# Attention probabilities transposed by TensorE, ScalarE and GpSimd, or by a DMA between SBUF buffers as 16-bit integers

## The chip, the cores and the metric

One NeuronCore of a Trainium2 chip runs the whole kernel. The metric is the device time of one execution in microseconds (us), as the median of several runs. The engines are PE (TensorE), DVE (VectorE), ACT (ScalarE), POOL (GpSimd) and SP (SyncE, which here only issues DMAs); each runs its own list of instructions in order and waits for the others on semaphores.

## What is computed

The block is a layer norm, a cross attention with fake quantisation and a gated residual, then a second layer norm, a SiLU feed-forward whose three weight matrices are looked up in a table of 16 values, and a second gated residual. 1024 tokens of 256 channels attend to 1024 keys with 16 heads of 16 channels. Cut to the attention, which the change touches:

```python
q = (x @ Wq + bq).reshape(1, B * N, H, hd)          # B*N = 1024, H = 16, hd = 16
kv = (cond @ Wkv + bkv).reshape(1, -1, 2, H, hd)
k, v = kv[:, :, 0], kv[:, :, 1]
...
q = _fq_sym(q, axis=-1)                             # round(x/s)*s, s = max|x| / 127
k = _fq_sym(k, axis=-1)
v = _fq_sym(v, axis=2)                              # one scale for each channel of v
attn = softmax(q @ k^T)
attn = _fq_unsigned(attn, axis=-1)                  # round(p/s)*s, s = max p / 255
out = attn @ v
```

Divided by the row's largest, a row of probabilities becomes 255 * exp(score - max), rounded to an integer from 0 to 255. The kernel computes just that, and divides by the sum of the exponentials at the end.

## The kernel before

**Tiles and units.** The 1024 tokens are 8 tiles (NT) of 128 (P). Each tile has 16 heads, and one head of one tile is a unit `u = 16 t + h`, so there are 128 units. What one unit does, engine after engine:

- PE, `scores` (L946): two products of 128x512 in fp16 fill one of the two PSUM buffers `S[u % 2]` with the negated scores of 128 queries against 1024 keys.
- DVE, `max_unit` (L699): a pass over S takes the minimum of each row plus ln 255 into `ebias`.
- ACT, `exp_unit` (L422): the exponential of S with that bias is written as 8-bit integers into `p8[u % 2]`; its sum goes to `psum_of_exp`.
- PE, `transpose_p` (L960): four 8-bit integers are read as one fp32 word, so 128x1024 bytes are two fp32 transposes of 128x128 into the PSUM bank `PT`.
- ACT (L431), or for head 9 of the tiles from 2 on DVE (L706): the words are copied from `PT` to `p8T` in SBUF.
- POOL (L339): the 1024 bytes of each row are turned into bf16 in `probsT`, of which there are four (NB).
- PE, `times_v` (L973): eight products with 128x16 integers of v add up in bank `O`. It comes three units after the scores (LAG = 3).

In iteration u PE issues `scores(u + 1)`, `transpose_p(u - 1)`, `times_v(u - 3)` and the work that stands beside it: the projection of the next tile's queries and of the attention's output, and the feed-forward of the tile two behind (`gate_up`, L1032; `down`, L1044). Small tables say at which head each piece of side work stands (ON, OT, PROJ, X1, YT, NORM, GU, SILU and so on). For the same heads DVE does its side work after `max_unit`, ACT after the exponential. The layer norm's outputs and the normalised attention go through `PT` too, beside the transposes of p (L964).

**The lookup.** In units 0 to 28 each iteration also decodes one of 30 pieces of the weights: DVE marks where a table entry stands (`mark_places`, L669), PE multiplies the marks by the entries (L992, up to 60 products of 16 columns), ACT stores the weights (L446). The marks need the indices on all partitions, which come in three rounds, one for each matrix: POOL converts them to 16 bits, SP writes them to HBM (L240) and, when they have landed, reads them back eight times (L247), 344 KB each, into `spread`. The third round's reads wait for the first matrix's marks, since they reuse its buffer. After that SP only stores the tiles' results (L251).

**After the loop** (L1085) the last units' transposes and products with v are interleaved with the feed-forward of tile 6, and then the chain of tile 7 runs alone.

## Time and profile before

| | us |
|---|---|
| median of 3 runs | 379.8 |
| lowest, highest | 378.74, 381.66 |
| span of the profiled execution | 381.7 |

The profile is of one execution. Its page gives busy times of each engine and a picture of the span in 40 slices. The trace behind it can be asked for groups of instructions in a stretch of time, for single instructions in order, for who waited for whom, for the chain of work that ended last and for the DMAs. "Idle before" is idle time of the engine ahead of an instruction, put down to the one that released it. PEclk or the granted clock is TensorE's clock as a share of 2.4 GHz; 0.50 is its lower level, 1.2 GHz.

### The profile page before, as it was taken

The page shows a single profiled execution, that of the slowest core. Times are in us where ns is not written, and L with a number is a line of the kernel's source. Part 1 is how long each engine was busy: PE and PEld are TensorE (multiplying, and loading weights), DVE is VectorE, ACT ScalarE, POOL GpSimd, SP SyncE. Part 2 cuts the span into 40 slices and gives each one's busy share as a digit, 9 for nine tenths or more (in the row PEclk, how much of TensorE's full clock was granted, in tenths as well). Part 3 has the DMA queues.
Part 4 walks back from the last instruction along what each step waited for, and adds up shares of the span by engine and source line. Part 5 has one row for each costly group of instructions (what it writes and reads, how often), then busy time and mean ns, then how long its engine had stood idle before and what let it go on. Part 6 is the DMA issues. An engine that isn't in the chain of part 4 may idle for free.

```text
span 381.7 us, 10230 instructions
## 1 busy us (share of the span) xinstructions
PE 312.3 (82%) x4008; PEld 246.6 (65%) x4008; DVE 293.4 (77%) x633; ACT 253.9 (67%) x494; POOL 181.2 (47%) x210
## 2 busy tenths in 40 slices
PE   7766574679099999988979979878897998888887
PEld 7446453567088788766756757666675675666776
DVE  0899492559256799769998998998999899889563
ACT  1186332336145677689879979988987997998611
POOL 5121123239213338345845765674584576555400
PEclk9998758555555799559999999999999999999999
DMA  7799889729910000000000000000000000000000
GB/s 239 233 195 114 117 159 131 114 42 118 126 20 3 3 3 4 2 2 0 3 3 14 2 2 15 3 2 14 2 3 1 15 2 0 16 2 2 15 15 14
DMA packets 6767, 16.87 MB, mean 44 GB/s; under 512 B 1600, under 2 KB 5056, under 8 KB 6336
## 3 DMA queue, kind: packets, MB, share of 16 engines
q1 hardware_dynamic: 4768, 14.78, 23.2%
q10 hardware_dynamic: 1952, 1.44, 1.3%
q8 instruction: 32, 0.52, 0.6%
q14 instruction: 15, 0.12, 0.1%
HBM read 14.11 MB, written 2.11 MB: 42 GB/s over the span
## 4 chain that ended last, share of the span: by engine, by line
PE 49%; issue 16%; DVE 13%; DMA 11%; ACT 7%; SPq 1%; POOL 1%; ACTq 0%; DVEq 0%; POOLq 0%
PE S L946 12%; PE W L992 8%; DMA idx_dram<-idx 8%; PE W L1032 8%; PE PT L960 7%; DVE vTint L699 5%; PE O L973 4%; PE W L1044 4%; ACT p L422 4%; DMA idx_sb<-idx 3%; DVE hot L669 2%; PE W L889 2%; PE S L1032 2%; PE W L1013 2%; DVE yn L748 2%
## 5 line engine op out<-in xcount | busy, mean ns | idle before, releaser
L339 POOL TENSOR_SCALAR probsT<-p8T 128x1024 bf16<-128x1024 uint8 x128 | 133.7, 1046 | 138.6 <-ACT p8T L431 133.0
L699 DVE TENSOR_SCALAR_CACHE_REDUCE vTint<-S 128x1024 bf16<-128x1024 f32 x128 | 155.5, 1219 | 17.4 <-PE S L946 16.3
L422 ACT ACTIVATE p<-S,ebias 128x1024 uint8<-128x1024 f32 x128 | 143.2, 1119 | 26.2 <-DVE vTint L699 25.4
L946 PE MATMUL S<-keysT,queriesT 128*128 128x512 f16 x256 | 86.5, 423 | 12.5 <-ACT p L422 6.7
L431 ACT COPY p8T<-PT 128x512 uint16<-128x512 uint16 x122 | 71.3, 584 | 3.7 <-PE PT L964 2.8
L960 PEld LDWEIGHTS PT<-ident,p 128*128 128x128 f32 x256 | 35.8, 155 | 52.4 <-issue 29.3
L973 PEld LDWEIGHTS O<-vint,probsT 128*128 128x128 bf16 x1024 | 54.8, 118 | 18.3 <-issue 10.3
L960 PE MATMUL PT<-ident,p 128*128 128x128 f32 x256 | 55.9, 304 | 10.6 <-DVE yn L748 7.5
L669 DVE TENSOR_SCALAR hot<-spread,group_sb 128x1280 bf16<-128x1280 bf16 (+3 forms) x60 | 34.5, 615 | 38.7 <-PE W L992 33.4
L973 PE MATMUL O<-vint,probsT 128*128 128x16 bf16 x1024 | 53.1, 178 | 11.7 <-issue 9.6
L992 PE MATMUL W<-pickers,hot 128*128 128x16 bf16 (+1 forms) x1608 | 48.2, 173 | 12.2 <-issue 11.4
L992 PEld LDWEIGHTS W<-pickers,hot 128*128 128x128 bf16 (+1 forms) x1608 | 46.5, 103 | 14.4 <-issue 13.8
L1044 PE MATMUL W<-wd,hT 128*128 128x256 f32 x96 | 24.9, 387 | 6.2 <-DVE queriesT L633 5.6
L946 PEld LDWEIGHTS S<-keysT,queriesT 128*128 128x128 f16 x256 | 18.2, 99 | 16.6 <-ACT p L422 9.6
L1032 PE MATMUL W<-yT,wg 128*128 128x128 f32 x160 | 27.1, 292 | 0.5 <-ACT yT L459 0.5
L422 ACT ACTIVATION_READ_ACCUMULATOR p<-S,ebias 128x1 f32 x128 | 25.6, 200 | 0.0
L1032 PE MATMUL W<-yT,wu 128*128 128x128 f32 x160 | 24.5, 276 | 0.0
L1044 PEld LDWEIGHTS W<-wd,hT 128*128 128x128 f32 x96 | 16.6, 190 | 8.5 <-DVE queriesT L633 6.1
L1032 PEld LDWEIGHTS W<-yT,wg 128*128 128x128 f32 x160 | 21.6, 196 | 0.7 <-ACT yT L459 0.7
L1032 PEld LDWEIGHTS W<-yT,wu 128*128 128x128 f32 x160 | 21.3, 194 | 0.0
L446 ACT COPY wg<-W 128x160 f32<-128x160 f32 (+1 forms) x9 | 2.6, 286 | 22.0 <-PE W L992 21.7
L446 ACT COPY wu<-W 128x160 f32<-128x160 f32 (+1 forms) x9 | 2.6, 286 | 20.7 <-PE W L992 20.7
(130 smaller groups left out, 355.4 us busy)
## 6 DMA issues: line engine op xcount, KB each, us to landing
spread<-idx_dram SPq DMA_DIRECT2D x24, 344.0 KB, 14.0
idx_sb<-idx SPq DMA_DIRECT2D x3, 688.0 KB, 12.6
idx_dram<-idx SPq DMA_DIRECT2D x3, 344.0 KB, 22.7
ctxT_sb<-ctxT SPq DMA_DIRECT2D x2, 512.0 KB, 8.1
x_sb<-x SPq DMA_DIRECT2D x1, 1024.0 KB, 9.6
out<-x SPq DMA_DIRECT2D x8, 128.0 KB, 1.7
wkv_sb<-Wkv ACTq DMA_DIRECT2D x2, 256.0 KB, 6.9
wq_sb<-Wq ACTq DMA_DIRECT2D x1, 256.0 KB, 10.5
```

Of the source, the lines that this page charges most:

```text
L339: pool.tensor_scalar(probsT[u % NB][:, :, :, :].rearrange("p a b c -> p (a b c)"), p8T[u % NB][:, :].bitcast(u8), 1.0, 0.0, ALU.mult, ALU. ...
L422: nc.scalar.activation(p8[u % 2][:, :], S[u % 2][:, :], ACT.Exp, bias=ebias[u % 2][:, :], scale=-1.0, accum_out=psum_of_exp[t % 2][:, h:h ...
L431: nc.scalar.copy(p8T[u % NB][:, :].bitcast(u16), PT[:, 0:BLK * P].bitcast(u16)).then_inc(s["pT_stored"], 1)
L669: last = nc.vector.tensor_scalar(target, source, group_sb[:, v:v + 1], None, ALU.is_equal)
L699: nc.vector.tensor_scalar(unused[:, u % 2, :], S[u % 2][:, :], math.log(PMAX), None, ALU.add, ALU.min, accum_out=ebias[u % 2][:, :]).then_ ...
L748: nc.vector.tensor_scalar(yn[:, :], x1[p % 2][:, :], mv2[:, 0:1], rs[1][:, :], ALU.subtract, ALU.mult).then_inc(s["yn_ready"], 1)
L946: last = nc.tensor.matmul(S[u % 2][:, c * HALF:(c + 1) * HALF], queriesT[t % 2][:, h, :], keysT[:, h // 2, c * HALF:(c + 1) * HALF], start ...
L960: last = nc.tensor.transpose(PT[:, b * P:(b + 1) * P], p8[u % 2][:, b * P * PACK:(b + 1) * P * PACK].bitcast(fp32), ident[:, :])
L973: last = nc.tensor.matmul(O[:, h * D:(h + 1) * D], probsT[u % NB][:, i // PACK, :, i % PACK], vint[:, i, h * D:(h + 1) * D], start=(i == 0 ...
L992: last = nc.tensor.matmul(W[0][0:rows, col:col + IR], hot[i % HOTS][v][:, first:first + rows], pickers[:, v, e, :], start=(v == e == 0), s ...
L1032: last = nc.tensor.matmul(group_bank(p, g)[:, half + j * P:half + (j + 1) * P], w[:, k, c * P:(c + 1) * P], yT[:, k, :], start=(k == 0), s ...
L1044: last = nc.tensor.matmul(W[1][:, 0:C], hT[:, c * P:(c + 1) * P], wd[:, c, :], start=(c == 0), stop=(c == FCH - 1))
```

## The change

ACT writes the exponentials as 16-bit unsigned integers into one of four buffers `probs` (NPB = 4, of u16). SP issues one DMA for each unit, a transpose from SBUF to SBUF, from `probs` (128x1024) to `probsT` (128 x 8 x 128). PE reads `probsT` as fp16, where an integer n up to 255 is the subnormal number n * 2^-24, and multiplies it by v, which is now held as fp16 integers. The factor 2^24 (UNIT) goes into the scale of v that is applied to the attention's output. The transposes of p on PE, the copies of them on ACT and DVE and the conversion on POOL are gone. `times_v` comes four units after the scores (LAG = 4), and the side work that depends on it (ON, OT, PROJ, X1, NORM) moves one head later. SP's list now holds all 128 transposes between its index transfers and its stores; the third round's eight reads stand behind the transpose of unit 8.

```diff
-    PACK = 4
-    BLK = KEYS // (P * PACK)
+    BLK = KEYS // P
+    UNIT = 2.0 ** 24
...
+    NPB = 4
...
-    LAG = 3
+    LAG = 4
...
-        QP, QBIAS, QMAX_AT, QSCALE, QINV = 1, 4, 4, 6, 7
+        QP, QBIAS, QMAX_AT, QSCALE, QINV = 1, 3, 4, 6, 7
...
-        ON, OT, PROJ, X1, YT = 3, 4, 5, 6, 14
+        ON, OT, PROJ, X1, YT = 4, 5, 6, 7, 14
...
+            for u in range(NT * H):
+
+                sp.wait_ge(s["probs_ready"], u + 1)
+                if u >= NB:
+                    sp.wait_ge(s["pv_ready"], u - NB + 1)
+                sp.dma_start_transpose(probsT[u % NB][:, :, :], probs[u % NPB][:, :]).then_inc(probsT_landed[u % NB], 16)
+                if u == SPREAD_LAST:
+                    sp.wait_ge(s["hot_ready"], len([q for q in PIECES if q[0] == 0]))
+                    spread_indices(2)
+                t, h = divmod(u, H)
+                if t >= 3 and h == STORE:
+                    store(t - 3)
...
-                pool.wait_ge(s["pT_stored"], u + 1)
-                if u >= NB:
-                    pool.wait_ge(s["pv_ready"], u - NB + 1)
-                pool.tensor_scalar(probsT[u % NB][:, :, :, :].rearrange("p a b c -> p (a b c)"),
-                                   p8T[u % NB][:, :].bitcast(u8), 1.0, 0.0, ALU.mult, ALU.add).then_inc(s["probsT_ready"], 1)
...
-                if u >= 2:
-                    act.wait_ge(s["pT_ready"], u - 1)
-                nc.scalar.activation(p8[u % 2][:, :], S[u % 2][:, :], ACT.Exp, bias=ebias[u % 2][:, :], scale=-1.0,
+                if u >= NPB:
+                    act.wait_ge(probsT_landed[(u - NPB) % NB], 16 * ((u - NPB) // NB + 1))
+                nc.scalar.activation(probs[u % NPB][:, :], S[u % 2][:, :], ACT.Exp, bias=ebias[u % 2][:, :], scale=-1.0,
...
-                pe.wait_ge(s["probsT_ready"], u + 1)
+                pe.wait_ge(probsT_landed[u % NB], 16 * (u // NB + 1))
...
-                for i in range(BLK * PACK):
-                    last = nc.tensor.matmul(O[:, h * D:(h + 1) * D], probsT[u % NB][:, i // PACK, :, i % PACK],
-                                            vint[:, i, h * D:(h + 1) * D], start=(i == 0), stop=(i == BLK * PACK - 1))
+                for i in range(BLK):
+                    last = nc.tensor.matmul(O[:, h * D:(h + 1) * D], probsT[u % NB][:, i, :].bitcast(fp16),
+                                            vint[:, i, h * D:(h + 1) * D], start=(i == 0), stop=(i == BLK - 1))
...
+            pool.wait_ge(s["v_step"], 4)
+            pool.tensor_scalar(vscale[:, :], vscale[:, :], UNIT, 1.0, ALU.mult, ALU.mult).then_inc(s["vscale_ready"], 1)
```

PE's list before, around heads 3 to 5 of one of the middle tiles; S is the scores, PT the transposes (from p and from the normalised output onorm), O the products with v, W the side work.

```order
L946 MATMUL S<-keysT,queriesT 128x512 x2
L960 MATMUL PT<-ident,p_0 128x128 x2
L973 MATMUL O<-vint,probsT 128x16 x8
L946 MATMUL S<-keysT,queriesT 128x512 x2
L960 MATMUL PT<-ident,p_1 128x128 x2
L964 MATMUL PT<-ident,onorm 128x128 x2
L973 MATMUL O<-vint,probsT 128x16 x8
L946 MATMUL S<-keysT,queriesT 128x512 x2
L960 MATMUL PT<-ident,p_0 128x128 x2
L1013 MATMUL W<-wp_sb,oT 128x256 x2
L973 MATMUL O<-vint,probsT 128x16 x8
```

The same stretch of PE's list with the change, from head 4 to head 6.

```order
L933 MATMUL S<-keysT,queriesT 128x512 x2
L960 MATMUL O<-vint,probsT 128x16 x8
L933 MATMUL S<-keysT,queriesT 128x512 x2
L943 MATMUL PT<-ident,onorm 128x128 x2
L960 MATMUL O<-vint,probsT 128x16 x8
L933 MATMUL S<-keysT,queriesT 128x512 x2
L960 MATMUL O<-vint,probsT 128x16 x8
L991 MATMUL W<-wp_sb,oT 128x256 x2
```

The pair of fp32 transposes in every iteration is gone; the transposes of onorm and the projection stand one head later, and the projection now comes behind the product with v.

SP's list before, from the write of the first matrix's indices on, with what it waits for.

```order
L240 DMA idx_dram<-idx 128x1376
L247 DMA spread<-idx_dram 16x11008 [waits kept1]
L247 DMA spread<-idx_dram 16x11008 x7
L240 DMA idx_dram<-idx 128x1376 [waits idx16_ready]
L247 DMA spread<-idx_dram 16x11008 [waits hot_ready,kept2]
L247 DMA spread<-idx_dram 16x11008 x7
L251 DMA out<-x_0 128x256 [waits res_ready]
```

SP's list with the change, the same place.

```order
L246 DMA idx_dram<-idx 128x1376
L239 DMA spread<-idx_dram 16x11008 [waits kept1]
L239 DMA spread<-idx_dram 16x11008 x7
L246 DMA idx_dram<-idx 128x1376 [waits idx16_ready]
L262 DMA_TRANSPOSE probsT<-probs 128x8x128 [waits probs_ready,kept2]
L262 DMA_TRANSPOSE probsT<-probs 128x8x128 [waits probs_ready] x3
L262 DMA_TRANSPOSE probsT<-probs 128x8x128 [waits pv_ready,probs_ready] x5
L239 DMA spread<-idx_dram 16x11008 [waits hot_ready]
L239 DMA spread<-idx_dram 16x11008 x7
L262 DMA_TRANSPOSE probsT<-probs 128x8x128 [waits pv_ready,probs_ready] x41
L255 DMA out<-x_0 128x256 [waits res_ready]
```

The first transpose stands behind the wait for the third write of indices (kept2), and the tenth behind the third round's eight reads, in one queue.

## Rows read from the trace of the kernel before

**Rows 1.** The page, part 1: busy us, share of the span, instructions.

```profile
PE 312.3 (82%) x4008; PEld 246.6 (65%) x4008; DVE 293.4 (77%) x633; ACT 253.9 (67%) x494; POOL 181.2 (47%) x210
```

**Rows 2.** Busy time by stage: start:end, length, engines, clock, DMA share, GB/s.

```profile
core 0: us, PE busy (x) PEld busy (x) DVE busy (x) ACT busy (x) POOL busy (x), PEclk, DMA share, GB/s
...
96.00:106.00 10.00, 0.36 (x12) 0.33 (x11) 1.37 (x3) 0.65 (x3) 2.14 (x2) 0.50 1.08 129
106.00:129.00 23.00, 23.00 (x493) 19.16 (x491) 15.77 (x28) 13.61 (x29) 6.55 (x7) 0.50 0.03 5
...
128.50:160.40 31.90, 30.95 (x711) 26.17 (x710) 28.57 (x66) 21.70 (x48) 16.04 (x19) 0.87 0.01 3
160.40:192.39 31.99, 28.85 (x280) 21.52 (x278) 26.04 (x56) 27.00 (x53) 19.84 (x23) 0.85 0.00 1
192.39:224.26 31.87, 27.78 (x272) 21.26 (x272) 28.88 (x64) 28.06 (x55) 20.28 (x23) 1.00 0.02 5
```

**Rows 3.** Groups by line in two middle tiles: count, busy us, mean ns, idle before.

```profile
L699 DVE TENSOR_SCALAR_CACHE_REDUCE vTint<-S 128x1024 bf16<-128x1024 f32 x32 | 38.9, 1220 | 4.2 <-PE S L946 3.9
L752 DVE SCALAR_TENSOR_TENSOR nt<-rs,vare 128x1 f32<-128x1 f32 x6 | 3.3, 552 | 0.0
...
L748 DVE TENSOR_SCALAR yn<-x,mv,rs 128x256 f32<-128x256 f32 x2 | 1.8, 884 | 0.0
...
L706 DVE COPY p8T<-PT 128x256 uint32<-128x256 uint32 x2 | 0.8, 424 | 1.1 <-PE PT L960 1.1
...
L431 ACT COPY p8T<-PT 128x512 uint16<-128x512 uint16 x30 | 17.6, 585 | 0.6 <-PE PT L964 0.6
...
L960 PE MATMUL PT<-ident,p 128*128 128x128 f32 x64 | 12.7, 280 | 3.1 <-DVE yn L748 2.2 <-ACT p8T L431 0.9
```

**Rows 4.** Two DVE lines, whole span: shortest/median/longest ns.

```profile
L752 DVE SCALAR_TENSOR_TENSOR nt<-rs,vare x24: 209/220/756, 151.6 to 368.8; 128x1 f32<-128x1 f32 x24
...
L748 DVE TENSOR_SCALAR yn<-x,mv,rs x8: 413/884/1132, 163.3 to 369.4; 128x256 f32<-128x256 f32 x8
```

**Rows 5.** In order of time, from 248.8 us: one unit's scores, minimum, exponential.

```profile
248.87 0.60 PE L946 MATMUL S<-keysT,queriesT 128*128 128x512 f16 x2 [0.41 <-ACT p L422]
...
249.69 1.22 DVE L699 TENSOR_SCALAR_CACHE_REDUCE vTint<-S 128x1024 bf16<-128x1024 f32 x1
...
250.95 1.11 ACT L422 ACTIVATE p<-S,ebias 128x1024 uint8<-128x1024 f32 x1
...
251.96 0.19 ACT L422 ACTIVATION_READ_ACCUMULATOR p<-S,ebias 128x1 f32 x1
```

**Rows 6.** The chain that ended last, in order of time, up to 108 us.

```profile
16.87 5.32 DMA idx_dram<-idx
...
79.70 0.87 PE S L946 x2
...
82.84 0.87 PE S L946 x2
...
96.04 9.64 issue
...
107.68 0.87 PE S L946 x2
```

**Rows 7.** PE and SP's queue in order of time, first tile.

```profile
54.79 0.43 SPq L240 DMA_DIRECT2D idx_dram<-idx  x1
...
80.36 0.63 PE L960 MATMUL PT<-ident,p 128*128 128x128 f32 x2
80.79 0.45 PE L973 MATMUL O<-vint,probsT 128*128 128x16 bf16 x8
...
84.07 4.21 SPq L247 DMA_DIRECT2D spread<-idx_dram  x8
```

**Rows 8.** DMA issues by line: count, KB each, median us to landing.

```profile
idx_dram<-idx SPq DMA_DIRECT2D x3, 344.0 KB, 22.7
...
out<-x SPq DMA_DIRECT2D x8, 128.0 KB, 1.7
```

More of the change, by code:

```diff
@@ L151, in gated_cross_attention_and_lut_ffn @@
         ebias = [sb(f"ebias{i}", [P, 1], fp32) for i in range(2)]
-        p8 = [sb(f"p8_{i}", [P, KEYS], u8) for i in range(2)]
-        p8T = [sb(f"p8T{i}", [P, BLK * P], u32) for i in range(NB)]
-        probsT = [sb(f"probsT{i}", [P, BLK, P, PACK], bf16) for i in range(NB)]
+        probs = [sb(f"probs{i}", [P, KEYS], u16) for i in range(NPB)]
+        probsT = [sb(f"probsT{i}", [P, BLK, P], u16) for i in range(NB)]
         S = [pb(f"S{i}", [P, KEYS], fp32) for i in range(2)]
@@ L172, in gated_cross_attention_and_lut_ffn @@
         s = {n: sem(n) for n in names}
+        probsT_landed = [sem(f"probsT_landed{i}") for i in range(NB)]
         in_ctx = [sem(f"in_ctx{c}") for c in range(2)]
@@ L234, in _, with spread_indices @@
                              lut[g:g + 1, :].broadcast_to([IR, VP])).then_inc(s["in_entry"], 16)
+            def spread_indices(m):
+                for v in range(VG):
+                    sp.dma_start(spread[m % 2][v * IR:(v + 1) * IR, :], idx_dram[m, :, :]).then_inc(in_spread[m], 16)
             for m in range(MATS):
@@ L967, in times_v, with transpose_y @@
+            def transpose_y(p):
+                pe.wait_ge(s["yn_ready"], p + 1)
+                pe.wait_ge(s["oT_stored"], 2 * (p + 1))
+                for k in range(CC):
+                    last = nc.tensor.transpose(PT[:, C + k * P:C + (k + 1) * P], yn[:, k * P:(k + 1) * P], ident[:, :])
+                last.then_inc(s["rowsT_ready"], 1)
             def times_v(u):
                 t, h = divmod(u, H)
-                pe.wait_ge(s["probsT_ready"], u + 1)
+                pe.wait_ge(probsT_landed[u % NB], 16 * (u // NB + 1))
@@ L1086, in _ @@
             gate_up(last_tile - 1, 0)
[L1087 removed]
+            times_v(NT * H - 4)
+            gate_up(last_tile - 1, 1)
             times_v(NT * H - 3)
[L1089 removed]
+            gate_up(last_tile - 1, 2)
             times_v(NT * H - 2)
[L1091 removed]
+            gate_up(last_tile - 1, 3)
             times_v(NT * H - 1)
[L1093 to L1102 removed]
+            transpose_o(last_tile)
             gate_up(last_tile - 1, 4)
```

117 lines of the change are left out of this document (33 added, 84 removed).

## The prediction

> **What bounds the kernel now.** I read the page's busy times first, then the stages, then the groups of lines in the middle tiles, and last the order of time of one unit. The page alone says little: PE is busy for 82% of the span, DVE for 77%, and no engine stands out [rows 1]. By stages it is clearer. From tile 2 on each tile of 16 units takes 31.9 us, 1.99 us a unit; in it DVE is busy for 28.88, ACT for 28.06, PE for 27.78 and POOL for 20.28 [rows 2]. Three engines are near full at once and each now and then waits for another, so no single cut is worth its whole length. The two buffers S give a second limit: one unit's scores start at 248.87, its minimum at 249.69, its exponential at 250.95, and the accumulator's read ends at 252.15 [rows 5]. That is 3.3 us, of which 0.22 us is DVE being late after the scores (0.60 long, so ready at 249.47). Without lateness the ring takes about 3.1 us, with small handoffs 3.4 at most, for two units, so 1.7 us a unit or 27.2 a tile. Tile 1 (128.5 to 160.4) still has the decoding, and PE is busy there for 30.95 of 31.90 us. In tile 0 PE runs at 1.2 GHz (clock 0.50) and is the bound: 23.00 busy of 23.00 us from 106 to 129 [rows 2], with 3.14 us from one unit's scores (79.70) to the next (82.84) [rows 6]. A wait put down to issue, from 96.04 to 105.68 [rows 6], falls into the third round's index reads, issued from 84.07 on [rows 7], while the DMA engines are full at 129 GB/s [rows 2]: PE stands still for 9.64 us with nothing to wait for in the program.
>
> **What the change removes.** On PE, two fp32 transposes a unit. At 2.4 GHz a pair takes about 0.41 us, 6.5 us a tile (12.7 us busy in two tiles) [rows 3]; at 1.2 GHz it is 0.43 us from its start to that of the products with v (80.36 to 80.79) [rows 7]. On ACT, the copy of 0.585 us, 15 times a tile, 8.8 us [rows 3], which leaves ACT 19 us a tile. On DVE, the copy for head 9, 0.42 us, and the wait of 0.55 ahead of it [rows 3]. On POOL nearly all of its work.
>
> POOL's absence should also shorten DVE. L752, a 128x1 operation, takes 209 ns at best and 220 in the median [rows 4], but 552 on average in the middle tiles, six times in two tiles; L748 takes 884 there and 413 at best [rows 3, 4]. I take these as DVE waiting while POOL works on SBUF, and expect (552-220)*3 + (884-413) = 1.5 us a tile back. That is inferred, so it is worth a rival below. DVE's busy time per tile then becomes 28.9-0.4-1.5 = 27.0 us. The products with v keep their count (8 a unit) and size; two-byte weights as before, at no change. The vscale operation is one 128x2 operation in POOL's idle time: nothing. The one-head shift of the side work keeps every distance but that to the tile's end, where tables have room: nothing in the loop.
>
> **What it adds.** One SBUF-to-SBUF transpose of 256 KB a unit, never seen in this trace. The lower bound of its pace is what SP needs to issue a DMA, 0.53 us (4.21 for 8) [rows 7]. The upper is the first write of indices, 344 KB in 5.32 us [rows 6], so 4.0 us for 256 KB, though another load shared that time. Between them, at 129 GB/s of the full index reads [rows 2], 256 KB take 2.0 us. The nearest single transfer is a store from SBUF, 128 KB landed 1.7 us after issue [rows 8], most of it latency; I take a pace of 1.0 to 1.5 us and a landing after 2.5 to 3 us. The slack is large: with LAG 4, exponential u ends about 1.6 iterations after PE's iteration u begins, and the product is due in iteration u+4, 2.4 units or 4.5 us later; the exponential u+4, which reuses the buffer, is due 5.9 us later. So the transfer is covered as long as its pace is under 1.8 us and its landing under 4.5. If that cover fails, the pace is the period of everything.
>
> Here the Trainium skill speaks both ways. "VectorE: DVE Perf Modes", section on the three transpose paths, gives a DMA transpose of 128x128 in bf16 1309 ns against 390 on TensorE, and advises TensorE where PSUM will do. "Advanced Engine Details and Errata", on the X-bar transpose, says such DMAs on trn2 are as fast as regular ones, 350 to 400 GB/s. An estimate by the second page is 0.7 us plus latency for 256 KB, hidden; an estimate by the first, block by block, is eight times 1.3, so 10.5 us a unit and a kernel beyond 1400 us. No row here shows a transpose, so the trace can't decide between them.
>
> **The sum, against the span of 381.7.**
>
> Middle tiles, t = 2 to 7: DVE's 27.0 busy plus the 3.0 us in which it idles now (31.88-28.88) would be 30.0; the waits for PE (3.9 us in two tiles [rows 3]) should halve as PE loses 6.5 us of work, so 29.0. That is 2.9 less a tile, 17 us for six. The floor by the ring is 27.2 (28 us for six), the other end 30.5 (8 us).
>
> Tile 1: PE falls from 30.95 to 24.5, DVE's 28.57 rules, with less of POOL in its way: 2.5 us.
>
> Tile 0: each iteration loses 0.43 us of PE. But SP's queue has two new obstacles. The third write of indices is issued at 54.79 and lands 22.7 us later [rows 7, 8], at 77.5. Only then does SP issue the first transpose; it lands at 80, the exponential of unit 4 waits for it, and the scores due at 79.70 come at about 81.6: 1.9 us lost. Then the third round's eight reads go out behind transpose 8, at about 91 instead of 84.07, and keep the engines full for 22 us as they do now (84 to 106), to 113. Transpose 9 is queued behind them and lands at about 114.5; exponential 13 and the product of unit 9, with all PE work behind it, wait for that. Before, PE stood in the same flood from 96.04 to 105.68 and started unit 12's scores at 107.68. With the change it gets 3 units further before it stops, and restarts 9 us later. At 3.1 us a unit that cancels. Counting 0.43 us for the some seven iterations outside the stalls, less 1.9: a gain of 1.
>
> The end: the last unit's way to its product is now issue plus landing, 3 us, for a transpose, a copy and a conversion of about the same length, interleaved with the feed-forward: 0.
>
> 381.7 - 17 - 2.5 - 1 = 361.2 for the profiled execution, 20.5 less. The median of the runs, 379.8, is 1.9 below the profiled span, so 359.3; I say 360.
>
> **Rivals.**
>
> *A. DVE gets nothing back from POOL* (12%). If L752 and L748 keep their lengths, DVE stays at 28.5 of a tile, and with 1.9 of waits a tile takes 30.4 or more: 9 us for six tiles, 1.5 for tile 1, 1 for tile 0. Time 369. For it: DVE is the busiest engine already [rows 2].
>
> *B. Transfer pace equals the present unit, about 2.0 us* (10%). The full queue's 129 GB/s is just that [rows 2]. Tiles stay near 31.9, tile 0 a little longer: 380, within 1%.
>
> *C. The transfer is the bound* (18%), the one on the other side. Place: SP's queue, or the 16 DMA engines. All 128 transposes pass there one behind the other, from 77.5 on, plus 22 us of index reads, and 20 us of tail behind the last product: 77.5 + 22 + 20 + 128c. It decides from c = 2.05 us on, where this is 382. At 2.3 us it gives 414, at 4.0 us 631. One form of it, 3 of the 18%, is that the eight 128x128 blocks of a unit are handled one by one like DMAs of their own: at the 0.53 us that SP needs for each [rows 7] they take 4.2 us a unit, so 657 us in all. The advice for TensorE in the Trainium skill's "VectorE: DVE Perf Modes", three transpose paths, points to this form. Against C as a whole: store and load rows are faster than 2 us for such a size, unless the engines are full.
>
> *D. PE is left at 1.2 GHz* (5%), since it works less. For it: the clock is at 0.50 in all of tile 0. Against a large loss: tile 2 ran at 0.85 on average, with PE slowed for part of it, in 31.99 us, no longer than the others [rows 2]. With the transposes gone a slow PE costs at most the gain: 372.
>
> The forecast itself has 55%, range 350 to 370. Faster by over 1%, which is about what a measurement here can tell from no change, is the forecast, A and D with a little taken off for what tile 0 may lose: 0.69. Within 1%: B and that remainder, 0.13. Slower: C, 0.18. The range reaches down to the ring's floor, 350, and up through B and the mild part of C, to 400; the rest of C, 12%, is left out.
>
> **What would show it.** Right: transposes land under 4.5 us after issue in the middle tiles; tiles of 28 to 30 us with DVE busy for over 90%; L752 near 220 ns; PE's wait in tile 0 moved to about 103 to 114 and put down to a DMA. Wrong: PE's products with v or ACT's exponentials waiting for `probsT` in every tile (B, C), a granted clock of 0.5 in the middle tiles (D), L752 still at 550 ns (A). A transfer whose pace or landing is larger than taken here is the most likely way for the prediction to fail, and PE's stop of tile 0 the next.

## The result, and the profile after

Before ran in 378.98 us (median of 20 runs, 376.31 to 383.37), the changed kernel in 381.94 (20 runs, 377.97 to 384.31), on the same chip. The ratio is 1.0063, with a 95% interval of 1.0034 to 1.0092: within 1%, and rather a little slower. The forecast was 360 us. The two profiled executions have spans of 381.7 and 380.4 us and so differ by 1.3 us the other way: the one of the kernel before is a long one (on record, executions of it with spans of 381.6 to 381.9 took 383.3 to 383.7 us, 4 to 5 above its median), while that of the changed kernel, 382.19 us, lies at its median. So what follows uses them for places and sizes, not for the sign.

The engines did get rid of the work. The page of the changed kernel, busy times, and the main queue of DMAs from its part 3 (packets, MB, share of 16 engines):

```profile
PE 288.9 (76%) x3752; PEld 220.0 (58%) x3752; DVE 272.4 (72%) x627; ACT 198.4 (52%) x372; POOL 48.9 (13%) x83
...
q1 hardware_dynamic: 139936, 48.35, 72.9%
```

Against [rows 1] PE has lost 23 us, DVE 21, ACT 55 and POOL 132, and the span 1. Nothing took their place: no engine is above 76%. So the time that the engines gave up went into waits, and the stages say where. Busy time by stage (start:end, length, engines, clock, DMA share, GB/s), the end of tile 0 and three stretches of one tile's length in the middle:

```profile
106.00:129.00 23.00, 9.64 (x254) 7.37 (x254) 6.39 (x12) 4.39 (x9) 0.00 (x0) 0.50 1.11 129
...
216.28:247.23 30.95, 25.05 (x242) 18.70 (x241) 26.54 (x62) 21.34 (x40) 3.75 (x8) 0.94 0.78 146
247.23:278.08 30.85, 24.94 (x241) 18.65 (x241) 26.54 (x62) 21.35 (x40) 3.76 (x8) 0.94 0.66 142
278.08:309.21 31.13, 25.24 (x242) 18.55 (x241) 26.54 (x62) 21.34 (x40) 3.76 (x8) 0.94 0.76 141
```

A middle tile takes 31.0 us instead of 31.9 [rows 2], with DVE busy for 2.3 us less than before. DVE's idle time has grown, from 3.0 to 4.4 us a tile. From 106 to 129 PE was busy for 23.00 of 23 us before; now for 9.64, under full DMA engines.

The start of the minimum (DVE) of some units, in us of each profiled span, shows how the balance comes about:

| unit | before | after | after minus before |
|---|---|---|---|
| 0 | 50.56 | 51.61 | +1.1 |
| 6 | 80.67 | 84.41 | +3.7 |
| 12 | 108.65 | 99.77 | -8.9 |
| 16 (tile 1) | 122.00 | 127.59 | +5.6 |
| 32 (tile 2) | 166.79 | 169.23 | +2.4 |
| 112 (tile 7) | 327.40 | 326.12 | -1.3 |
| 127 | 355.96 | 353.87 | -2.1 |
| end | 381.7 | 380.4 | -1.3 |

Tile 0 costs 5.6 us (1.1 of it already there at unit 0), tile 1 gives 3.2 back, tiles 2 to 7 together 4.5, and the end costs 0.8. These are differences of two single executions.

**The middle tiles.** Groups in the two tiles from 216.28 to 278.08 (count, busy us, mean ns, idle before and its releasers):

```profile
L697 DVE TENSOR_SCALAR_CACHE_REDUCE vTint<-S 128x1024 f16<-128x1024 f32 x32 | 39.1, 1222 | 6.1 <-PE S L933 5.4
L438 ACT ACTIVATE probs<-S,ebias 128x1024 uint16<-128x1024 f32 x33 | 36.8, 1114 | 13.9 <-DVE vTint L697 13.9
L933 PE MATMUL S<-keysT,queriesT 128*128 128x512 f16 x64 | 19.2, 382 | 8.2 <-ACT probs L438 8.0
...
L471 ACT ACTIVATE hT<-W 128x256 f32<-128x256 f32 x6 | 2.3, 380 | 6.0 <-PE W L1010 6.0
L744 DVE SCALAR_TENSOR_TENSOR nt<-rs,vare 128x1 f32<-128x1 f32 x6 | 1.3, 215 | 0.0
...
L740 DVE TENSOR_SCALAR yn<-x,mv,rs 128x256 f32<-128x256 f32 x2 | 0.8, 410 | 0.0
```

Read it as a circle: DVE's minimum waits for PE's scores (5.4 us in the two tiles, 3.9 before [rows 3]), PE's scores wait for ACT's exponential to leave a buffer S (8.0), ACT's exponential waits for DVE's minimum (13.9). All three engines have slack and all three wait, each for the next. L744 and L740 are the L752 and L748 of [rows 3], down from 552 and 884 ns to 215 and 410. No row here names the transfer.

Nor does the transfer's own row show trouble here. All transposes of the changed kernel: duration of the issue on SP's queue, shortest, median, longest ns; then issue to landing:

```profile
L262 SPq DMA_TRANSPOSE probsT<-probs x128: 1231/1233/14927, 78.6 to 356.7; - x128
...
DMA to landing us min/median/max: 2.7/2.8/22.8
```

Half of them land within 2.8 us, as taken. The longest, 22.8, belongs to tile 0.

The fall of the clock in the middle tiles is new. TensorE before was granted 2.4 GHz in the whole tile of [rows 2] from 192.39; now each middle tile has a stretch at 1.2. Around the projection of one tile's output, near 245 us, windows by stage, then two rows in order of time:

```profile
243.00:244.60 1.60, 0.52 (x12) 0.42 (x11) 1.60 (x4) 1.34 (x3) 0.00 (x0) 1.00 0.93 209
244.60:248.00 3.40, 3.40 (x19) 2.80 (x20) 2.39 (x8) 2.69 (x6) 1.18 (x3) 0.58 0.84 128
...
248.00:270.00 22.00, 18.60 (x191) 14.17 (x189) 18.85 (x44) 14.58 (x26) 2.57 (x5) 0.99 0.56 127
```

```profile
244.52 0.60 PE L933 MATMUL S<-keysT,queriesT 128*128 128x512 f16 x2 [1.08 <-ACT probs L438]
...
245.18 2.05 PE L991 MATMUL W<-wp_sb,oT 128*128 128x256 f32 x4
```

PE is busy for only 0.52 of 1.60 us, waits 1.08 for ACT, and the granted clock goes to its lower level for 3.4 us. The four products of the projection (L991) that begin in it take 2.05 us. The same happens once in each tile from 233 on (the clock falls at 245, 276, 307 and 337 us).

**Tile 0.** SP's queue in order of time:

```profile
55.79 0.43 SPq L246 DMA_DIRECT2D idx_dram<-idx  x1
78.60 16.23 SPq L262 DMA_TRANSPOSE probsT<-probs  x9
94.88 3.82 SPq L239 DMA_DIRECT2D spread<-idx_dram  x8
98.80 30.59 SPq L262 DMA_TRANSPOSE probsT<-probs  x7
```

And PE's rows after its stops (in brackets what it waited for):

```profile
81.46 0.38 PE L960 MATMUL O<-vint,probsT 128*128 128x16 f16 x8 [6.72 <-DMA probsT<-probs]
...
102.78 0.24 PE L979 MATMUL W<-pickers,hot 128*128 128x16 bf16 x4
113.70 1.66 PE L979 MATMUL W<-pickers,hot 128*128 128x16 bf16 x56 [10.67 <-issue]
115.21 1.01 PE L933 MATMUL S<-keysT,queriesT 128*128 128x512 f16 x2
121.68 0.38 PE L960 MATMUL O<-vint,probsT 128*128 128x16 f16 x8 [5.45 <-DMA probsT<-probs]
```

The first transpose lands at 81.4, and PE has waited 6.72 us for it. The third round's reads go out at 94.88, the transpose of unit 9 right behind them at 98.80. It lands 22.8 us later, at 121.6. In between PE stops at 103.0 within a run of 60 products, for 10.67 us put down to issue as in the kernel before, resumes at 113.70, and meets the second wait soon after: two stops one behind the other.

### The profile page after: what moved, and what is told of

Read it like the earlier page. It is cut to its first block, busy times and chain, and to the rows that moved or that the text cites. A ratio compares the mean times of both kernels' runs of the same rounds, so it can differ in the third digit from the quotient of the medians.

```text
span 380.4 us, 9359 instructions
## 1 busy us (share of the span) xinstructions
PE 288.9 (76%) x3752; PEld 220.0 (58%) x3752; DVE 272.4 (72%) x627; ACT 198.4 (52%) x372; POOL 48.9 (13%) x83
## 4 chain that ended last, share of the span: by engine, by line
PE 39%; DMA 25%; DVE 17%; issue 13%; ACT 3%; SPq 2%; POOL 0%; DVEq 0%; ACTq 0%
DMA idx_dram<-idx 14%; PE S L933 10%; DVE vTint L697 10%; PE W L1010 8%; DMA probsT<-probs 8%; PE W L979 7%; PE W L991 4%; DMA idx_sb<-idx 3%; PE O L960 3%; PE W L1022 2%; ACT probs L438 2%; SPq L239 2%; PE W L877 2%; PE S L1010 1%; PE PT L951 1%
## 5 line engine op out<-in xcount | busy, mean ns | idle before, releaser
L438 ACT ACTIVATE probs<-S,ebias 128x1024 uint16<-128x1024 f32 x128 | 142.7, 1115 | 67.1 <-DVE vTint L697 52.4
L697 DVE TENSOR_SCALAR_CACHE_REDUCE vTint<-S 128x1024 f16<-128x1024 f32 x128 | 156.3, 1221 | 25.2 <-PE S L933 23.3
L933 PE MATMUL S<-keysT,queriesT 128*128 128x512 f16 x256 | 91.0, 442 | 30.7 <-ACT probs L438 24.4
L960 PEld LDWEIGHTS O<-vint,probsT 128*128 128x128 f16 x1024 | 46.3, 100 | 50.2 <-issue 17.7
L960 PE MATMUL O<-vint,probsT 128*128 128x16 f16 x1024 | 45.9, 172 | 16.5 <-DMA probsT<-probs 12.9
L1010 PEld LDWEIGHTS W<-yT,wg 128*128 128x128 f32 x160 | 26.1, 218 | 7.1 <-DVE hT L760 3.1
L1022 PE MATMUL W<-wd,hT 128*128 128x256 f32 x96 | 25.5, 393 | 3.8 <-DVE queriesT L631 3.2
L438 ACT ACTIVATION_READ_ACCUMULATOR probs<-S,ebias 128x1 f32 x128 | 25.0, 196 | 0.0
L471 ACT ACTIVATE hT<-W 128x256 f32<-128x256 f32 x20 | 7.6, 381 | 21.6 <-PE W L1010 21.6
L991 PE MATMUL W<-wp_sb,oT 128*128 128x256 f32 x32 | 14.6, 603 | 0.0
L757 DVE SCALAR_TENSOR_TENSOR hT<-hT,W 128x256 f32<-128x256 f32 x20 | 8.2, 409 | 4.8 <-ACT hT L471 4.8
## 6 DMA issues: line engine op xcount, KB each, us to landing
idx_dram<-idx SPq DMA_DIRECT2D x3, 344.0 KB, 22.8
```

The source lines that it names most:

```text
L438: nc.scalar.activation(probs[u % NPB][:, :], S[u % 2][:, :], ACT.Exp, bias=ebias[u % 2][:, :], scale=-1.0, accum_out=psum_of_exp[t % 2][:, ...
L697: nc.vector.tensor_scalar(unused[:, u % 2, :], S[u % 2][:, :], math.log(PMAX), None, ALU.add, ALU.min, accum_out=ebias[u % 2][:, :]).then_ ...
L757: nc.vector.scalar_tensor_tensor(h, h, 1.0, group_bank(p, g)[:, 0:FB * P], ALU.add, ALU.mult).then_inc(s["silu_step"], 1)
L933: last = nc.tensor.matmul(S[u % 2][:, c * HALF:(c + 1) * HALF], queriesT[t % 2][:, h, :], keysT[:, h // 2, c * HALF:(c + 1) * HALF], start ...
L960: last = nc.tensor.matmul(O[:, h * D:(h + 1) * D], probsT[u % NB][:, i, :].bitcast(fp16), vint[:, i, h * D:(h + 1) * D], start=(i == 0), s ...
L991: last = nc.tensor.matmul(W[1][:, 0:C], oT[:, k, :], wp_sb[:, k, :], start=(k == 0), stop=(k == CC - 1))
```

## Experiments

**Theory.** The transfer is hidden in the middle tiles. What remained there is (a) the circle of scores, minimum and exponential over two buffers S, with DVE's side work in it, and (b) the stretch at 1.2 GHz that PE's new idle time brings. In tile 0, (c) transposes stand in one queue with 2.75 MB of index reads and come late. **Rivals.** The transposes' traffic slows the middle tiles (DMA share 0.66 to 0.78, none before); the pace of a transfer is near the period of a unit; PE's issue stop alone, and not the transposes, makes tile 0 long. The unit starts below are those of the minimum on DVE.

### Only four transposes

```diff
-                sp.dma_start_transpose(probsT[u % NB][:, :, :], probs[u % NPB][:, :]).then_inc(probsT_landed[u % NB], 16)
+                if u < NB:
+                    sp.dma_start_transpose(probsT[u % NB][:, :, :], probs[u % NPB][:, :]).then_inc(probsT_landed[u % NB], 16)
...
-                pe.wait_ge(probsT_landed[u % NB], 16 * (u // NB + 1))
+                pe.wait_ge(probsT_landed[u % NB], 16)
```

ACT's wait is cut down in the same way. This kernel leaves the later transposes out: its products with v use the first four units' probabilities all the time.

> The changed kernel, in which SP issues only the transposes of units 0 to 3; PE then multiplies the same four buffers again and again, so the attention's output is that of wrong probabilities, and no DMA but the index reads and the stores is in flight after unit 3. Theory R (ring): the middle tiles of the changed kernel take 31 us because scores, minimum and exponential pass through two PSUM buffers with DVE's and ACT's side work in between, and the DMA has no part in it; tiles stay at 30.5 to 31.0 us, and only tile 0 gains: the wait for the queue behind the index reads (8 us at 114 to 122) goes, so 372 to 375 us. Theory D (DMA): landing or contention of the transposes sets the middle tiles; then they fall to 28 to 29 us and the time to 357 to 362.

375.14 us against 379.46 of before on that chip, ratio 0.985 (0.976 to 0.993). One middle tile by stage:

```profile
228.78:259.56 30.78, 24.87 (x246) 18.59 (x243) 26.53 (x62) 21.34 (x40) 3.76 (x7) 0.94 0.02 6
```

DMA share 0.02 instead of 0.78, and the tile is as long as with all transposes, with the same busy times and clock. The traffic has no part in the length of the middle tiles. Unit 16 starts at 123.56 instead of 127.59: the queued transposes cost tile 0 4.0 us. The end, from the minimum of unit 127 on, takes 25.7 us, as in the kernel before, where the changed kernel takes 26.5 and PE waits 0.7 us for the last transpose. The issue stop stays, before the same product as in the changed kernel (56 left of 60):

```profile
113.98 1.67 PE L980 MATMUL W<-pickers,hot 128*128 128x16 bf16 x56 [10.23 <-issue]
```

### Index traffic on POOL's queue

```diff
+            def spread_indices(m):
+                for v in range(VG):
+                    pool.dma_start(spread[m % 2][v * IR:(v + 1) * IR, :], idx_dram[m, :, :]).then_inc(in_spread[m], 16)
...
+            pool.wait_ge(kept[1], 16)
+            spread_indices(1)
...
+                if u == SPREAD_LAST:
+                    pool.wait_ge(kept[2], 16)
+                    pool.wait_ge(s["hot_ready"], len([q for q in PIECES if q[0] == 0]))
+                    spread_indices(2)
```

The third write goes to POOL too, and SP keeps round 1 and the transposes.

> The changed kernel with the second and third round's index reads and the third round's write issued by POOL, in a queue of their own, so that no transpose stands behind them in SP's queue and the first one does not wait for the third write. Theory Q (order in the queue): the waits of 7 us at 74 to 81 and of 8 us at 114 to 122 come from the order in SP's queue; both shrink to under 3 us, unit 16 starts 6 to 8 us earlier, 373 to 376 us. Theory E (engines): the 16 DMA engines are full until the reads are done, and the transposes add 1.5 us each to their work whatever the queue; then at most 2 to 3 us are gained, 379 us. In both PE's stop put down to issue (10.7 us) stays.

387.05 us, ratio 1.020 (1.013 to 1.027): slower. Unit 16 starts at 132.85. PE's stops from 70 us on:

```profile
74.34 0.57 PE L984 MATMUL W<-pickers,hot 128*128 128x16 bf16 x15 [7.66 <-issue]
86.30 0.70 PE L984 MATMUL W<-pickers,hot 128*128 128x16 bf16 x20 [6.80 <-issue]
114.50 1.66 PE L984 MATMUL W<-pickers,hot 128*128 128x16 bf16 x56 [7.96 <-issue]
129.56 0.59 PE L938 MATMUL S<-keysT,queriesT 128*128 128x512 f16 x1 [10.29 <-issue]
```

The wait of 6.72 us for the first transpose is gone, but a stop for issue of 6.80 stands nearly in its place. Beside the last stop ACT waits for a transpose all the same, as its row shows:

```profile
129.96 1.11 ACT L443 ACTIVATE probs<-S,ebias 128x1024 uint16<-128x1024 f32 x1 [10.80 <-DMA probsT<-probs]
```

That the order in SP's queue is the cost is refuted: with the reads in another queue PE still stops for issue, and a transpose still lands late. The Trainium skill says as much: "DMA: Bandwidth & Descriptors", section "Issuing engines are not separate DMA queues", has DMAs of all issuers run on the same 16 engines and interleave; the waits of 10.29 and 10.80 us here agree.

The total of this run is no clean price, for the edit does one thing more. POOL's issuing (52.97 to 57.86) now stands ahead of its memsets of the weights, for which ACT, and PE behind it, wait:

```profile
58.61 0.29 ACT L459 COPY wg<-W 128x160 f32<-128x160 f32 x1 [5.63 <-POOL wu L313]
```

Unit 3 starts 3.9 us later than in the changed kernel (65.90, 61.99), and unit 16 is 5.3 us late, so only 1.4 us of that comes after unit 3.

### Each transpose twice

```diff
                sp.dma_start_transpose(probsT[u % NB][:, :, :], probs[u % NPB][:, :]).then_inc(probsT_landed[u % NB], 16)
+                if u >= NB:
+                    sp.wait_ge(extra_landed[u % NB], 16 * (u // NB))
+                sp.dma_start_transpose(ctxT_sb[:, :, :].rearrange("p a b -> p (a b)").bitcast(u16)[:, u % NB * KEYS:(u % NB + 1) * KEYS].rearrange("p (a b) -> p a b", a=BLK), vint[:, 0:4, :].rearrange("p a b -> p (a b)").bitcast(u16)).then_inc(extra_landed[u % NB], 16)
```

The second one, of the same size, writes a buffer that is no longer used.

> The changed kernel with a second transpose of the same size behind each one, from a constant tile to a tile that nobody reads. If one transpose occupies the queue for 1.2 us (what SP takes to issue one), two take 2.5 us, and the middle tiles become 40 us; if for 1.5 us, 48 us; if for under 0.95, tiles stay at 31 us. Theory R expects a tile of 32 times the pace and no other wait; 430 to 500 us in all.

500.97 us, ratio 1.319 (1.306 to 1.331). A middle tile, and who waits in it:

```profile
233.16:278.85 45.69, 31.55 (x240) 20.58 (x240) 26.97 (x62) 21.46 (x39) 3.76 (x7) 0.78 0.97 186
```

```profile
ACT probs L442 <- DMA probsT<-probs: 23.6, 16, 3.7
```

Now the transfer is the bound: share 0.97, and every exponential of the tile waits for a landing. 45.69 us for 32 transposes are 1.43 us each. With one a unit, at 1.94 us a unit, the engines keep up: the pace is 0.5 us under the period.

### PE kept busy

```diff
+                    if t >= 2 and 4 <= h <= 6:
+                        keep_warm(O[:, C:HALF], 8)
                     if not first:
                         beside(t, h)
```

Eight products of 128x128 into an unused half of bank O, at three heads of each tile from 2 on.

> The changed kernel with 8 small products (128 columns, into unused columns of bank O) on PE after the products with v at heads 4, 5 and 6 of the tiles from 2 on, where PE stands idle before its clock falls. If the fall of the clock to 1.2 GHz for 3.4 us in each middle tile costs what its slowed products show (the projection of the output takes 1.91 us there and 0.87 at full clock, and the gate products behind it 0.6 us more), tiles go from 31.0 to 29.5 us and the time falls by 6 to 9 us. If the fall lies in slack, tiles stay within 0.4 us of 31.0 us, and the clock alone goes up from 0.94 to 1.00.

373.35 us, ratio 0.981 (0.973 to 0.988).

```profile
233.35:262.97 29.62, 24.50 (x270) 18.45 (x266) 26.54 (x62) 21.33 (x40) 3.76 (x7) 1.00 0.83 148
```

More work on PE, and the tile is 1.3 us shorter: clock 1.00, DVE and ACT as busy as without. All tiles from 233 to 322 us take 29.6. DVE's idle time is now 3.08 us a tile, what it was before the change (3.0), and of it the minimum's wait for PE's scores is 3.9 us in two tiles, also as before:

```profile
L697 DVE TENSOR_SCALAR_CACHE_REDUCE vTint<-S 128x1024 f16<-128x1024 f32 x33 | 40.3, 1221 | 4.8 <-PE S L933 3.9
```

So the tile with the clock kept is shorter than before the change by just what DVE's work lost, 2.3 us.

### The exponential of half a row

On top of the filled version, ACT takes 512 of the 1024 columns from tile 2 on:

```diff
+                part = slice(0, KEYS if t < 2 else HALF)
-                nc.scalar.activation(probs[u % NPB][:, :], S[u % 2][:, :], ACT.Exp, bias=ebias[u % 2][:, :], scale=-1.0,
+                nc.scalar.activation(probs[u % NPB][:, part], S[u % 2][:, part], ACT.Exp, bias=ebias[u % 2][:, :], scale=-1.0,
```

> The kernel with PE filled, in which ACT takes the exponential of only 512 of the 1024 columns from tile 2 on, so that part of the computation is left out; DVE's and PE's work is unchanged. Theory R (the middle tiles are set by the ring of scores, minimum and exponential over two buffers, 3.3 us for two units, plus the side work in it): the exponential falls by about 0.5 us in each turn of the ring, and a tile goes from 29.6 us to 27.0 to 27.8, where DVE's 26.5 us of work stop it. Theory S (DVE alone sets them, by how its side work is placed): tiles stay at 29.0 to 29.6 us.

368.96 us, ratio 0.970 (0.961 to 0.979).

```profile
228.78:257.48 28.70, 24.25 (x266) 18.39 (x265) 26.25 (x63) 14.85 (x40) 3.75 (x7) 1.00 0.82 152
```

The tile falls by 0.92 us, between the two theories. ACT's busy time fell by 6.5 us a tile, and ACT already idled for a quarter of it; so the length of one exponential counts, not ACT's load. Yet it doesn't count in full (0.4 us less in each of 16 exponentials gave 0.92): DVE's 26.25 us and its side work lie in the same circle. That they are the reason was argued, not isolated.

### Two query steps one head earlier

On top of the filled version, DVE's bias and maximum of the next queries each move one head earlier, so that the maximum leaves the head where the attention's output is normalised:

```diff
-        QP, QBIAS, QMAX_AT, QSCALE, QINV = 1, 3, 4, 6, 7
+        QP, QBIAS, QMAX_AT, QSCALE, QINV = 1, 2, 3, 6, 7
```

> The kernel with PE filled, with DVE's first two steps for the next tile's queries at heads 2 and 3 and not at 3 and 4, so that head 4 has 0.67 us of side work on DVE and not 1.08. Theory R expects 0.3 to 0.5 us less a tile, 29.2 us, since side work of more than the ring's slack of 0.4 us in one head delays it; theory S (only DVE's total counts) expects 29.6 us, unchanged.

373.59 us, ratio 0.983 (0.977 to 0.988); the runs don't tell it from the filled version alone. The tile does: 29.30 us in both of two tiles, 0.32 less.

```profile
229.58:258.88 29.30, 24.58 (x270) 18.47 (x267) 26.47 (x62) 21.34 (x40) 3.74 (x7) 1.00 0.83 149
```

### The third round's reads after unit 6

```diff
-        SPREAD_LAST = 8
+        SPREAD_LAST = 6
```

> The changed kernel with the third round's eight index reads behind the transpose of unit 6 and not of unit 8. If the loss in tile 0 comes from these reads ending late (they were issued at 94.9 us, and at 84.1 in the kernel before), they are issued at about 89.5 us, transpose 7 is then held in place of transpose 9 and the wait ends 5 us earlier, so units from 16 on start 4 to 5 us earlier: 377 us. If the DMA engines' total work in tile 0 sets its end whatever the order, less than 1.5 us is gained.

384.94 us, ratio 1.013 (1.009 to 1.017): slower by 1.3%. Unit 16 starts at 131.19, 3.6 us later than in the changed kernel. SP's reads, and the long stop of PE:

```profile
89.83 3.99 SPq L239 DMA_DIRECT2D spread<-idx_dram  x8
```

```profile
119.45 0.38 PE L960 MATMUL O<-vint,probsT 128*128 128x16 f16 x8 [13.91 <-DMA probsT<-probs]
```

The reads start 5 us earlier, but the transpose behind them, issued at 93.93, lands 25.5 us later, at 119.4: only 2.2 us before the one of the changed kernel. And it is the transpose of unit 7, not of unit 9, so two more units stand behind it.

### The first transposes not held back

The wait for the third write's landing (kept2) moves from ahead of the first transpose to ahead of the third round's reads:

```diff
-                sp.wait_ge(kept[m], 16)
                 if m < 2:
+                    sp.wait_ge(kept[m], 16)
                     spread_indices(m)
...
                 if u == SPREAD_LAST:
+                    sp.wait_ge(kept[2], 16)
```

> The changed kernel in which SP waits for the third write of indices only ahead of the third round's reads, and not ahead of the first transpose. If the order in the queue alone held the first transposes (they stand behind 2.75 MB of reads and the write in any case), the first one lands at 78.6 to 80 us and not at 81.4: 1.5 to 2.5 us are gained in tile 0, 379.5 us. If the explicit wait was what held them, they land before 75 us and 5 to 6 us are gained.

380.74 us against 380.43, ratio 1.004 (0.999 to 1.008): no gain. SP issues the first transpose 21 us earlier, and it lands only 0.9 us earlier:

```profile
57.09 38.07 SPq L262 DMA_TRANSPOSE probsT<-probs  x9
```

```profile
80.53 0.38 PE L961 MATMUL O<-vint,probsT 128*128 128x16 f16 x8 [5.03 <-DMA probsT<-probs]
```

The semaphore was not what held it. Issued at 57.09, behind the second round's reads, it takes 23.4 us.

### The reads one behind each transpose

```diff
                 if u == SPREAD_LAST:
                     sp.wait_ge(s["hot_ready"], len([q for q in PIECES if q[0] == 0]))
-                    spread_indices(2)
+                if SPREAD_LAST <= u < SPREAD_LAST + VG:
+                    spread_indices(2, [u - SPREAD_LAST])
```

with SPREAD_LAST = 7, so that reads and transposes of units 7 to 14 take turns.

> The changed kernel in which the third round's eight index reads go out one at a time, each behind the transpose of one of the units 7 to 14. Theory Q (what hurts is that a transpose and PE's stream stand behind 2.75 MB at once): a read takes 2.7 us of the engines and a transpose 1.44, so units 8 to 15 come every 4.2 us where PE alone needs 2.7; that is 12 us of waits in place of the present 10.7 + 8.0, so 5 to 7 us less, 375 us, and PE's stop put down to issue at 103 to 114 us is gone or under 3 us. If the engines' total work sets it, the end of tile 0 stays within 2 us of the changed kernel's: 380 us.

379.47 us against 380.88, ratio 1.000 (0.995 to 1.005). No transpose lands late and unit 16 starts at 121.04, 6.5 us earlier than in the changed kernel. But the last read goes out at 119.90 and lands 8.7 us later, the decoding waits for it, and unit 17 starts at 129.41:

```profile
119.90 8.69 DMA spread<-idx_dram
```

Unit 18 is 1.1 us ahead of the changed kernel, unit 32 2.2 us. Most of the wait only changed its name, which is the second of the two theories.

### Combinations

The filled version with the query steps early, and ACT's tanh with gate products and SiLU steps of the third group (TANH, GU, SILU) one to two heads later:

```diff
-        GU = (0, 2, 6, 7, 9, 10)
+        GU = (0, 2, 6, 7, 10, 11)
...
-        TANH = (3, 7, 10)
+        TANH = (3, 8, 12)
...
-        SILU = (5, 6, 8, 9, 11, 14)
+        SILU = (5, 6, 9, 10, 13, 14)
```

> The kernel with PE filled and the query steps early, and besides with the second and third group's tanh on ACT at heads 8 and 12 and not at 7 and 10, so that ACT doesn't stand before it for PE's gate products (0.9 us a tile there), with the work that follows moved one to two heads later. If these waits of ACT delay the ring, tiles go from 29.3 to 28.6 to 29.0 us; if they lie in its slack, 29.2 to 29.4.

377.87 us, ratio 0.992 (0.987 to 0.997), where the filled version with the query steps early had 0.983 (0.977 to 0.988). Two tiles by stage:

```profile
230.98:261.25 30.27, 25.90 (x270) 19.60 (x266) 26.40 (x62) 21.35 (x40) 3.75 (x7) 0.94 0.78 145
261.25:290.19 28.94, 24.33 (x270) 18.49 (x266) 26.45 (x63) 21.25 (x40) 3.75 (x7) 1.00 0.83 151
```

These two tiles are the cleanest price of the clock: one program, one execution, and 1.3 us between a tile in which the clock falls (at 250.6 us) and one in which it doesn't. The new order is better by 0.36 us where the clock stays up, but the clock falls in three of four tiles. In both tiles shown PE waits alike for ACT at the heads from which its work was moved, for 0.86 and then 1.16 us:

```profile
249.62 0.60 PE L933 MATMUL S<-keysT,queriesT 128*128 128x512 f16 x2 [1.16 <-ACT probs L438]
...
279.90 0.60 PE L933 MATMUL S<-keysT,queriesT 128*128 128x512 f16 x2 [1.16 <-ACT probs L438]
```

So the wait alone doesn't decide whether the clock falls, and what does is open. In this version the order could not be had without the loss.

The filled version, the query steps early and the reads one by one, together:

> PE filled, the query steps early, and the index reads one at a time together. If the three act apart, 29.3 us a middle tile (1.7 less than the changed kernel's, 10 us over six) and what the reads alone bring: 366 to 370 us if that is 5 us, 371 to 374 if it is nothing.

370.27 us (369.44 to 371.45) against 380.88, ratio 0.977 (0.968 to 0.986), between what was expected if the reads bring 5 us and if they bring nothing. Its middle tile:

```profile
227.93:257.23 29.30, 24.58 (x270) 18.45 (x266) 26.47 (x63) 21.36 (x40) 3.76 (x7) 1.00 0.81 149
```

With two reads behind each of four transposes instead:

```diff
-                if SPREAD_LAST <= u < SPREAD_LAST + VG:
-                    spread_indices(2, [u - SPREAD_LAST])
+                if SPREAD_LAST <= u < SPREAD_LAST + VG // 2:
+                    spread_indices(2, [2 * (u - SPREAD_LAST), 2 * (u - SPREAD_LAST) + 1])
```

> The edits of the filled, earlier and one-by-one version together, with the third round's eight index reads issued two behind each of the transposes of units 7 to 10 instead of one behind each of units 7 to 14. In the one-by-one version the last read was issued at 119.6 us and DVE waited 8.5 us for the reads to land; in pairs the last is issued at about 100 and lands about 22 later, 122. Theory Q (the lateness of the last read costs tile 0): unit 18 starts at about 129.5 instead of 132.4, total 367 to 368. Theory F (the engines are full in any order, so only the place of the wait changes): a transpose among the pairs lands 10 us or more late, unit 18 stays at 132 to 134, total 370 to 372. In both, tiles of 29.3 us at a granted clock of 1.00 from tile 3 on.

372.5 us (368.18 to 375.58) against 381.18, ratio 0.973 (0.967 to 0.980). PE stands still for issue, 6.4 us until 111.60 and then 8.7 us in one piece, and unit 18 starts at 133.00 (132.42 one by one):

```profile
125.02 0.58 PE L934 MATMUL S<-keysT,queriesT 128*128 128x512 f16 x1 [8.65 <-issue]
```

That is the time and the start that theory F expected, though the wait is PE's for issue and not for a late transpose. The intervals of the two versions overlap, so they can't be told apart. Both are 2.3 to 2.7% faster than the kernel before. In tile 0 these orders of the queue moved the wait to another place and hardly changed its length.

## Why the prediction failed

**Middle tiles: predicted 29.0 us, measured 31.0, so 4.5 us for six tiles instead of 17** (tile 2 gave next to nothing: 33.0 us from unit 32 to 48 in both, at a clock of 0.95 before and 0.83 after). The step that failed is "the waits for PE (3.9 us in two tiles [rows 3]) should halve as PE loses 6.5 us of work, so 29.0". They rose to 5.4. PE's busy time fell by only 2.8 us a tile, from 27.8 to 25.0, part of its gain being lost to the lower clock. The part ahead of it held: DVE busy 26.5 (27.0 predicted), L752 215 ns (220), L748 410 (413); ACT fell to 21.3 and not to the 19 predicted, which entered no sum. But DVE's idle time rose from 3.0 to 4.4 us a tile. Two causes, with their sizes:

- Of the 2.0 us missed, 1.3 to 1.4 are the granted clock (filled version, 31.0 to 29.6; 30.27 against 28.94 within one execution of the version with the tanh moved). I had this as rival D with 5%, and argued that a tile at 0.85 took no longer [rows 2]. The stretch there, 160.40 to 192.39, is not tile 2, as the starts of the minima show: from unit 32 to unit 48 it goes from 166.79 to 199.82. By its own bounds the tile with a slow clock in it was 1.2 us longer than the next, with DVE as busy (first row tile 2, second tile 3 of the kernel before). And I counted only PE's load, not that the projection, the product the residual waits for, would be the one that is slow.

```profile
166.79:199.82 33.03, 28.87 (x274) 22.45 (x275) 28.95 (x63) 28.78 (x55) 20.72 (x24) 0.95 0.01 2
199.82:231.69 31.87, 27.79 (x274) 21.27 (x273) 28.87 (x63) 28.07 (x55) 20.28 (x24) 1.00 0.02 5
```

- The rest, 0.6, is a forecast fall of the waits by 1.0 us that did not come at all (3.08 us of idle in the filled version, 3.0 before; the minimum's wait for PE 3.9 us in two tiles in both), against 0.5 that DVE's work fell further than forecast. PE's scores wait for ACT (8.0 us in two tiles, 6.5 in the filled version, 1.7 before), so PE's freed time turned into its own wait and not into earlier scores. The ring that I had as a floor of 27.2, and DVE's load of 26.5, are not two bounds of which the larger holds: the half exponential (0.92) and the query steps (0.32) both shorten the tile, so both parts act. That they add up where side work stands between two minima fits this, but was argued.

**Tile 1: predicted -2.5, measured -3.2** between units 16 and 32. Right in size, but the stretch that I read as tile 1 (128.5 to 160.4) was not the tile either: its units take 44.8 us before, at a clock of 0.77, and 41.6 after, at 0.62.

**Tile 0: predicted -1, measured +5.6**, of which 1.1 at unit 0 already. The first transpose landed at 81.4 (80 predicted) and unit 6 was 3.7 late, 2.7 without the start (1.9 predicted): right in kind. The step that failed is "With the change it gets 3 units further before it stops, and restarts 9 us later. At 3.1 us a unit that cancels." It did get further (unit 12 8.9 us earlier), but the reads went out at 94.9, not 91, the transpose behind them landed at 121.6, not 114.5, and the issue stop did not go away: it came first, and the transpose's wait after it. I had taken one wait in the place of the other. Without the late transposes (four only) unit 16 is 4.0 us earlier.

**The end: predicted 0, measured +0.8.** PE waits 0.7 us for the last transpose, and with four transposes only the end is as long as before (25.7 us), so a landing of 2.8 us was longer there than the way it replaced.

The sum with these sizes is +5.6 - 3.2 - 4.5 + 0.8 = -1.3 for the profiled execution, its own difference; the medians differ by +3.0. The gap of 4.3 us is about what the traced execution of the kernel before lies above its median. Its clock is at 2.4 GHz from 170 us to the end of the loop and its tiles there are equal within 0.1 us, so the 4.3 us were probably lost before that, and what the change typically loses in tiles 0 to 2 is more than the table shows. No trace here settles it.

**Rivals.** A: refuted, DVE got back the 1.5 us that were forecast, though no run took away POOL's work alone. The Trainium skill's "SBUF — State Buffer", section "SBUF: two separate sides", has DVE and GpSimd share one port pair that one of them holds for a whole instruction; the 552 ns that became 215 agree with it. B: refuted, the pace is 1.43 us; its total, within 1%, came true by luck, out of a late transpose in tile 0 and a slower clock. C: refuted, for it needs a pace of 2.05 us or more. D: its mechanism was there, at 1.3 us a tile, so up to 8 over six tiles; its 372 had allowed 12. The form of C to which the advice in the Trainium skill's "VectorE: DVE Perf Modes" pointed, 4.2 us a unit, is 2.8 us above the measured pace. Nor does the rule of the Trainium skill's "Advanced Engine Details and Errata", section "X-Bar Transpose (TRN2)", hold here: an estimate by its 350 to 400 GB/s is 0.7 us for 256 KB, and the doubled kernel shows 1.43, so 183 GB/s. The measured pace is inside the 1.0 to 1.5 that the prediction took from rows.

## To carry to other kernels

Where several engines wait for each other in a ring, work taken from an engine that already waits there can simply lengthen its wait; credit what the busiest engine loses, and then look at what the freed engine's idle time does to its clock. A transfer that is hidden in the steady state can still be late where other transfers fill the engines; there its landing counts from the end of that flood, whoever issues it, and a stop that is already there doesn't cancel against the new one unless both wait for the same thing.

## What the hardware showed

- A transpose by DMA from SBUF to SBUF, 128x1024 of 16 bits, lands 2.8 us after its issue, takes 1.23 us of SP's queue to issue, and comes every 1.43 us when one follows the other. Behind eight reads of 344 KB it lands 22.8 us after its issue, and 25.5 in the version with earlier reads.
- 24 products of 128x128 more per tile on PE made the tile 1.3 us shorter, because the granted clock stayed at 2.4 GHz.
- The long stops put down to issue stand at few places of PE's program: with 56 of 60 products left in the changed kernel (until 113.70 us, 10.67 long), with four transposes (113.98, 10.23), with POOL's queue (114.50, 7.96), with the first transposes not held (111.41, 7.57) and with the reads one by one (107.62, 5.06); with the reads after unit 6 at an earlier one, 35 left (103.58, 6.41). Time and length differ, and all fall into the index reads. The page of the changed kernel has a queue of kind instruction:

```profile
q8 instruction: 29, 0.48, 0.6%
```

```profile
q1 hardware_dynamic: 29, 0.33, 135.5%
q8 instruction: 1, 0.02, 5.9%
```

  It is the same at the other stops in the third round's reads: the packet ends at 103.93 in the kernel before (PE resumes at 105.68), at 111.97 with four transposes (113.98), at 112.53 and 128.07 with POOL's queue (114.50, 129.56), at 109.53 with the first transposes not held (111.41), at 102.05 with the reads after unit 6 (103.58), at 106.01 and 115.99 with the reads one by one (107.62, 117.75), at 109.93 and 123.68 with the pairs (111.60, 125.02). So each of these stops ends 1.3 to 2.0 us after such a packet. "Runtime: NRT & Kernel Launch" of the Trainium skill, section "Instruction fetch mechanics", has engines refill their instruction memory by DMA in blocks of 16 KiB, mostly hidden. The size agrees; at these stops they are not hidden. That the stops are such refills, late among the reads, is borne out by the times of eleven stops in eight kernels, but no run moved the program's blocks against the reads, and the records don't say which engine a packet is for.
